# A fused attention and expert kernel: another order of jobs in the odd tile periods, and of SP's loads and padding

## The chip, the cores and the metric

The kernel runs on one core of a Trainium2 chip. The metric is the device time of one execution in microseconds, the median of several runs. The span is the time from the first to the last instruction of one profiled execution.

## What is computed

A transformer block on x of 8 x 256 x 288 (2048 tokens; the kernel receives 32 x 64 x 288 and a condition per sequence of 64 tokens). Cut to what matters:

```python
mod = silu(c) @ w_adaln + b_adaln                  # shifts, scales and gates, per sequence
h = modulate(layernorm(x), sh_msa, sc_msa)
q, k, v = split(h @ w_qkv + b_qkv)                 # 16 heads of 18
o = softmax(q @ k.T * 18 ** -0.5) @ v
x = x + g_msa * (o @ w_proj + b_proj)
xn = modulate(layernorm(x), sh_mlp, sc_mlp)
top2 of xn @ w_gate over 4 experts, softmax of the two logits as weights
moe = sum over the two experts of weight * (gelu(xn @ w1[e] + b1[e]) @ w2[e] + b2[e])
return x + g_mlp * moe
```

Attention runs within a sequence of 64 tokens (32 sequences).

## The kernel before

The 2048 tokens are 16 tiles of 128 rows, two sequences each. Each engine runs its own program, in order, and semaphores join them.

**Attention stage.** One period per tile, t = 0 to 15. Projections of queries and keys (jobs QK) are made for two tiles at once, so periods differ by parity: with u = t // 2 + 1, an even period makes QK(4u), QK(4u+1) and QK(4u+2), an odd one makes QK(4u+3), transposes the normalised rows of the next pair but one (T1(2u+2) and T1(2u+3)) and projects the values of the next pair (V(2u) and V(2u+1)). Every period also transposes the attention's output of its tile (OT(t)) and projects that of the tile before (PJ(t-1)). These jobs write banks 1 to 3 of PSUM in turn (`JOBS`, `BANK`, lines 325 and 326). `job` (line 1255) makes TensorE wait, before each of them, until the job three places earlier has been read (`wait_read(*issued[-4])`, line 1260).

The jobs' readers are: ScalarE copies T1 and OT to a high half, and VectorE makes the low half from the rest (`lo_of_x`, line 903, and `lo_of_o`, line 909; each is the lines 899 and 901 of `lo_of_tile`). T1 and OT count as read once VectorE is done. ScalarE alone reads QK and V. VectorE reads PJ (`residual`, line 941).

Softmax with a maximum subtracted: `max_scores(t)` makes the scores once in bf16 (line 1284), VectorE's `neg_max` reduces them (line 919), `move_max` transposes the maxima (line 1294), `add_max` adds them to the queries (line 927), `scores(t)` makes the scores again (line 1307), ScalarE's `softmax(t)` takes the exponential of tile t (line 736), `weigh_values(t)` multiplies with the values (PV, line 1321) and `normalise` divides by the sums (lines 935 to 939). `max_scores(t + 1)` waits for the exponential of tile t.

Router: `norm2(t-1)` (lines 959, 961), `gate(t-1)` (line 970) multiplies the rows with the four gate columns, ScalarE's `sum_logits(t-1)` (line 723) adds them up, at the end of ScalarE's period, so ahead of the next tile's exponential. In odd periods from t = 3 on, `select(w)` (line 982 and after) ranks the logits of two tiles, `count_places` (lines 1268 to 1272) counts on TensorE, `route(w)` (line 999 and after) computes the rows' places, and GpSimd scatters the rows of the pair to DRAM by expert (line 599). GpSimd also normalises the rows of tiles four and five ahead (lines 578 to 581).

VectorE's order in a period is in `period(t)` of its program (line 1038), TensorE's in its own (line 1325), ScalarE's in the loop at line 755.

**Expert stage.** Items of 256 rows, expert by expert; the number of items of each is read at run time. For each item TensorE transposes the rows (line 1205), multiplies with w1 (line 1405) and with w2 (line 1418), GpSimd gathers the sums so far (line 649) and scatters the new ones (line 655). SP loads the rows of the next item (`load_rows`, line 481) and the gates of this one (`load_gates`, line 485), the raw weights of the next expert (`load_w1`, `load_w2`; ScalarE rounds them at line 680), and writes zero rows behind each expert's last row (`write_padding`, line 494). `over_items` (line 359) runs the first items one by one with work between them and the rest in a loop. The first item's rows are loaded early, ahead of the last scatters, if the count of expert 0 after 12 tiles (`n_early`) is high enough.

## Time and profile before

| | us |
|---|---|
| median of three runs | 583.08 |
| the three runs | 576.75, 583.08, 586.86 |
| the profiled execution | 577.66 |
| its span | 575.9 |

| engine | busy us | share of the span |
|---|---|---|
| TensorE matmuls | 476.7 | 83% |
| VectorE | 335.2 | 58% |
| ScalarE | 252.1 | 44% |
| GpSimd | 198.3 | 34% |

Busy time is an average over stages. The attention stage lasts to about 286 us, the expert stage from there to the end. A row of the timeline gives an instruction or a merged group with its start, its duration, the engine, the line and, in brackets, how long the engine had idled just before and what ended that. The table by stretch gives each engine's busy time in a stretch, and the TensorE clock that was granted, as a share of 2.4 GHz.

### The profile page before, as it was taken

What the parts mean: (1) busy time and instruction counts of PE and PEld (TensorE: products, weight loads), DVE (VectorE), ACT (ScalarE), POOL (GpSimd) and SP (SyncE); (2) the same over time, 40 slices, a digit from 0 to 9 for tenths busy, and PEclk for the clock granted to TensorE, in tenths of its full rate; (3) what the DMA queues carried; (4) which work ended last, traced back from release to release, by engine and by line L of the source; (5) the groups of instructions that cost most, each with busy time, mean ns of one, the idle gap of its engine ahead of it and who ended that gap; (6) DMA issues with size and microseconds to landing.
All of it is one profiled execution on the core that took longest, in us unless ns stands there. A gap on an engine that the chain in (4) does not pass through costs nothing.

```text
span 575.9 us, 15444 instructions
## 1 busy us (share of the span) xinstructions
PE 476.7 (83%) x5568; PEld 447.8 (78%) x5568; DVE 335.2 (58%) x836; ACT 252.1 (44%) x576; POOL 198.3 (34%) x232
## 2 busy tenths in 40 slices
PE   0857979787979788873297998998999999999990
PEld 0137978787878787763196998997999999999990
DVE  5362476666757576877746555474674455544451
ACT  1014444444444444562265542774674444444440
POOL 6055033374544543034333232224333222223221
PEclk9958988798988889865589999997999999999996
DMA  8685103943523232354658152565222222232320
GB/s 285 219 185 115 45 2 102 298 111 112 126 95 84 94 83 96 84 202 162 213 189 317 37 178 84 169 198 173 73 61 77 72 83 87 85 87 79 87 73 7
DMA packets 36468, 71.00 MB, mean 123 GB/s; under 512 B 4203, under 2 KB 24813, under 8 KB 36410
## 3 DMA queue, kind: packets, MB, share of 16 engines
q1 hardware_dynamic: 28802, 47.94, 30.0%
q0 software_dynamic: 5872, 20.06, 9.6%
q10 hardware_dynamic: 1736, 2.23, 1.2%
q8 instruction: 36, 0.59, 0.4%
q14 instruction: 22, 0.18, 0.1%
HBM read 49.27 MB, written 21.68 MB: 123 GB/s over the span
## 4 chain that ended last, share of the span: by engine, by line
PE 63%; DVE 11%; issue 9%; DMA 6%; POOL 5%; SPq 2%; ACT 2%; DVEq 0%; POOLq 0%; ACTq 0%
PE ps L1418 20%; PE ps L1405 20%; PE ps L1180 12%; PE ps L1321 6%; POOL rows_scratch L599 2%; DMA w_ada_sb<-in_L_cond_b_adaln_dram 2%; PE ps L1205 2%; DVE y L961 1%; DMA rows_scratch<-pad_rows 1%; PE ps L1198 1%; DVE gated L970 1%; DVE y L959 1%; DMA xr<-rows_scratch 1%; PE ps L1284 1%; DMA rows_scratch<-y,places 1%
## 5 line engine op out<-in xcount | busy, mean ns | idle before, releaser
L1405 PE MATMUL ps<-xT,w1s 128*128 128x256 f32 (+1 forms) x1071 | 133.6, 287 | 9.6 <-issue 5.2
L1405 PEld LDWEIGHTS ps<-xT,w1s 128*128 128x128 f32 (+1 forms) x1071 | 131.8, 196 | 10.7 <-issue 5.9
L1418 PE MATMUL ps<-w2s,hs 128*128 128x288 f32 x918 | 127.5, 298 | 0.0
L1418 PEld LDWEIGHTS ps<-w2s,hs 128*128 128x128 f32 x918 | 123.3, 190 | 0.9 <-DVE hs L1131 0.6
L655 POOL DMA_INDIRECT out_dram<-y_out,item_to x34 | 40.0, 1175 | 167.1 <-DVE y_out L1150 152.6
L1131 DVE TENSOR_TENSOR hs<-h,hs 128x512 fp32r<-128x512 f32 (+1 forms) x85 | 52.5, 637 | 59.1 <-ACT hs L789 59.0
L1180 PE MATMUL ps<-h,wqk 128*128 128x256 f32 (+1 forms) x448 | 67.0, 307 | 16.7 <-DVE h L901 16.7
L1180 PEld LDWEIGHTS ps<-h,wqk 128*128 128x128 f32 (+1 forms) x448 | 62.0, 212 | 18.4 <-DVE ox L901 15.9
L788 ACT ACT_TABLE_LOAD x17 | 21.8, 1283 | 111.1 <-PE ps L1405 111.1
L599 POOL DMA_INDIRECT rows_scratch<-y,places x32 | 35.1, 1097 | 58.9 <-issue 58.9
L788 ACT ACTIVATE h<-ps 128x512 f32<-128x512 f32 (+1 forms) x85 | 47.6, 559 | 16.4 <-PE ps L1405 9.3
L649 POOL DMA_INDIRECT acc<-out_dram,next_w x34 | 41.5, 1221 | 27.6 <-issue 27.6
L789 ACT ACTIVATE hs<-ps 128x512 fp32r<-128x512 f32 (+1 forms) x85 | 47.6, 561 | 0.0
L1321 PEld LDWEIGHTS ps<-va,pT 64*64 64x64 f32 x1024 | 36.3, 152 | 8.2 <-issue 7.3
L1141 DVE TENSOR_TENSOR y_add<-ps,b_b 128x288 f32<-128x288 f32 x34 | 15.6, 457 | 46.5 <-PE ps L1418 46.4
L1321 PE MATMUL ps<-va,pT 64*64 64x19 f32 x1024 | 37.7, 221 | 5.4 <-issue 4.4
L723 ACT ACTIVATE gated<-gated 128x288 f32<-128x288 f32 x64 | 27.5, 431 | 23.4 <-DVE gated L970 23.3
L919 DVE TENSOR_REDUCE mpad<-ps 128x16 bf16<-128x1024 f32 x16 | 19.6, 1228 | 26.0 <-PE ps L1284 26.0
L587 POOL TENSOR_SCALAR rstd<-mv 128x1 f32<-128x1 f32 x16 | 3.7, 229 | 73.5 <-DVE mv L951 73.0
L1180 PE MATMUL ps<-wp,ox 128*128 128x288 f32 (+1 forms) x112 | 22.7, 351 | 7.1 <-DVE ox L901 7.1
L578 POOL TENSOR_SCALAR y<-x_sb,mv,rstd 128x288 f32<-128x288 f32 x14 | 19.3, 1378 | 20.6 <-DMA mods<-mods_scratch 20.3
L704 ACT ACTIVATE kT<-ps 128x512 f32<-128x512 f32 x16 | 9.6, 598 | 38.0 <-PE ps L1180 38.0
(178 smaller groups left out, 695.9 us busy)
## 6 DMA issues: line engine op xcount, KB each, us to landing
mods<-mods_scratch SPq DMA_DIRECT2D x16, 432.0 KB, 5.9
xr<-rows_scratch SPq DMA_DIRECT2D x18, 360.0 KB, 3.3
w_raw<-in_L_cond_w_dram SPq DMA_DIRECT2D x4, 1296.0 KB, 8.8
item_g<-rows_scratch SPq DMA_DIRECT2D x17, 288.0 KB, 4.3
mods<-mods_scratch SPq DMA_DIRECT2D x16, 288.0 KB, 6.2
w_raw<-in_L_cond_w_dram SPq DMA_DIRECT2D x4, 1152.0 KB
rows_scratch<-pad_rows SPq DMA_DIRECT2D x5, 648.0 KB, 6.9
x_sb<-in_x_dram SPq DMA_DIRECT2D x4, 576.0 KB, 15.2
```

The costliest lines, as they stand in the source:

```text
L599: nc.gpsimd.indirect_dma_start(rows_dram, bass.IndirectOffsetOnAxis(ap=places[:, choice, i, 0:1], axis=0), y2[:, i, :], None).then_inc(row ...
L649: nc.gpsimd.indirect_dma_start(acc[:, i, :], None, out_rows, bass.IndirectOffsetOnAxis(ap=next_w[:, i, E:E + 1].bitcast(I32), axis=0), bou ...
L655: nc.gpsimd.indirect_dma_start(out_rows, bass.IndirectOffsetOnAxis(ap=item_to[:, i:i + 1], axis=0), y_out[:, i, :], None, bounds_check=T - ...
L723: last = nc.scalar.activation(gated[:, e, :], gated[:, e, :], ACT.Copy, accum_out=logits[:, t % TPC, e:e + 1])
L788: nc.scalar.activation(h32[:, p % 2, 0:w], pair_slot(p), ACT.Gelu_apprx_tanh)
L789: nc.scalar.activation(hs[:, 0, 2 * p:2 * p + w // IR, :], pair_slot(p).rearrange("p (j t) -> p j t", t=IR), ACT.Gelu_apprx_tanh).then_inc ...
L919: V.tensor_reduce(mpad[:].rearrange("p g (i w) -> p g i w", w=HW)[:, :, :, HD], ps[:, 4:8, HG * N:2 * HG * N].rearrange("p i (g k) -> p g ...
L1131: V.tensor_tensor(lo, h32[:, p % 2, 0:w], hi, ALU.subtract).then_inc(h_ready, 1)
L1180: last = M(out_ap, stat(rows, a), mov(rows, b), start=(n == 0), stop=(n == len(PAIRS) - 1))
L1321: last = M(ps[rows, PV, VW * h:VW * (h + 1)], pT[rows, h % 4, h // 4, :], va[rows, t % TPC, h, :], start=True, stop=True)
L1405: last = M(unit_slot(j), w1s[e % 2][rows, a, j, :], xT[rows, b, :], start=(k == 0), stop=(k == len(PAIRS) - 1))
L1418: last = M(ps[:, 4 + i, 0:C], hs[:, a, j, rows], w2s[e % 2][:, b, j, :], start=(j == 0 and k == 0), stop=(j == HJ - 1 and k == 2))
```

## The change

In the odd periods the two transposes T1 and the maxima of the next tile go ahead of PJ and PV on TensorE, both V jobs go ahead of OT, and the ring of banks follows. VectorE takes neg_max first in every period, then in odd periods the first lo_of_x; select comes after normalise, the second lo_of_x after add_max, lo_of_o ahead of route, and gate last. In even periods lo_of_o goes ahead of gate. ScalarE follows the order of the jobs, with the exponential of the router's weights (`weigh_choice`) ahead of the first V job. On SP, the first item's early load needs 512 rows where it needed 256, the wait for the last scatter moves behind the load of the second item's rows, and the late padding (now from 768 rows of expert 0 on, before from 512) moves from between the first and the second item to between the second and the third; w2's load stays behind the first item.

```diff
--- before.py
+++ after.py
@@ -305,19 +305,13 @@
             jobs, even, u = [], t % 2 == 0, t // 2 + 1
             if u < NP:
                 jobs.append(("QK", 4 * u + (0 if even else 3)))
+            if not even and u + 1 < NP:
+                jobs += [("T1", 2 * u + 2), ("T1", 2 * u + 3)]
             if t > 0:
                 jobs.append(("PJ", t - 1))
-            if even and u < NP:
-                jobs += [("QK", 4 * u + 1), ("QK", 4 * u + 2)]
-            if not even and u < NP:
-                if u + 1 < NP:
-                    jobs.append(("T1", 2 * u + 2))
-                jobs.append(("V", 2 * u))
+            if u < NP:
+                jobs += [("QK", 4 * u + 1), ("QK", 4 * u + 2)] if even else [("V", 2 * u), ("V", 2 * u + 1)]
             jobs.append(("OT", t))
-            if not even and u < NP:
-                if u + 1 < NP:
-                    jobs.append(("T1", 2 * u + 3))
-                jobs.append(("V", 2 * u + 1))
             return jobs
 
         FIRST = ([("T1", 0), ("T1", 1)] + [("QK", j) for j in range(4)] + [("T1", 2), ("T1", 3), ("V", 0), ("V", 1)])
@@ -453,7 +447,7 @@
             n_early = sp.value_load(early[0:1, 0:1], min_val=0, max_val=T)
             sp.wait_ge(rows_sent, upto(NP - 2))
             sp.wait_ge(t1_done, upto(NT))
-            with sp.If(n_early >= IR):
+            with sp.If(n_early >= 2 * IR):
                 sp.dma_start(xr[:], rows_dram[0:IR, 0:XR].rearrange("(i p) c -> p i c", p=P)).then_inc(ld_rows, 16)
             sp.wait_ge(x2_ready, upto(NT))
             store_x2(slice(NT - TPC, NT))
@@ -485,9 +479,8 @@
                 sp.dma_start(item_g[:], rows_dram[bass.ds(row, IR), XR:XW].rearrange("(i p) c -> p i c", p=P)
                              ).then_inc(ld_item_g, 16)
 
-            sp.wait_ge(rows_sent, upto(NP))
-
             def write_padding():
+                sp.wait_ge(rows_sent, upto(NP))
                 for e in range(E):
 
                     for n in range(2 if e == E - 1 else 1):
@@ -496,13 +489,14 @@
                 sp.wait_ge(pads_out, 16 * (E + 1))
 
 
-            with sp.If(end[0] < 2 * IR):
+            with sp.If(end[0] < 3 * IR):
                 write_padding()
-            with sp.If(n_early < IR):
+            with sp.If(n_early < 2 * IR):
+                sp.wait_ge(rows_sent, upto(NP))
                 load_rows(row_of(0))
 
             def late_padding(first):
-                with sp.If(end[0] >= 2 * IR):
+                with sp.If(end[0] >= 3 * IR):
                     write_padding()
 
             def item(n):
@@ -510,13 +504,10 @@
                 wait_apart(sp, next_kept, upto(n + 1))
                 load_rows(row_of(n + 1))
                 wait_apart(sp, y_gate, upto(IT * n))
+                sp.wait_ge(rows_sent, upto(NP))
                 load_gates(row_of(n))
 
-            def after_first(first):
-                late_padding(first)
-                next_w2(0)
-
-            over_items(sp, counts, 0, item, after_first, lambda first: None, lambda first: next_w1(1))
+            over_items(sp, counts, 0, item, lambda first: next_w2(0), late_padding, lambda first: next_w1(1))
             over_items(sp, counts, 1, item, lambda first: next_w2(1), lambda first: None, lambda first: next_w1(2))
             over_items(sp, counts, 2, item, lambda first: next_w2(2))
             over_items(sp, counts, 3, item)
@@ -758,13 +749,13 @@
                     w1_hi(0)
                 if t == NT - 1:
                     w2_hi(0)
-                first, *others = [job for job in own_jobs(t) if job[0] in evict]
-                evict[first[0]](first[1])
-                if select_period(chosen) == t:
-                    weigh_choice(chosen)
-                    chosen += 1
-                for kind, n in others:
-                    evict[kind](n)
+                routed = select_period(chosen) == t
+                for kind, n in own_jobs(t):
+                    if routed and (kind, n) in (("V", t + 1), ("OT", t)):
+                        weigh_choice(chosen)
+                        chosen, routed = chosen + 1, False
+                    if kind in evict:
+                        evict[kind](n)
                 if t > 0:
                     sum_logits(t - 1)
             sum_logits(NT - 1)
@@ -1039,27 +1030,26 @@
 
                 u, even = t // 2 + 1, t % 2 == 0
                 chosen = [w for w in range(NP) if select_period(w) == t]
-                for w in chosen:
-                    select(w)
-                if even and t + 1 < NT:
+                if t + 1 < NT:
                     neg_max(t + 1)
+                if not even and u + 1 < NP:
+                    lo_of_x(2 * u + 2)
                 if t > 0:
                     residual(t - 1)
                 normalise(t)
-                if not even and t + 1 < NT:
-                    neg_max(t + 1)
-                    if u + 1 < NP:
-                        lo_of_x(2 * u + 2)
+                for w in chosen:
+                    select(w)
                 if t + 1 < NT:
                     add_max(t + 1)
+                if not even and u + 1 < NP:
+                    lo_of_x(2 * u + 3)
                 if t > 0:
                     norm2(t - 1)
-                    gate(t - 1)
+                lo_of_o(t)
                 for w in chosen:
                     route(w)
-                lo_of_o(t)
-                if not even and u + 1 < NP:
-                    lo_of_x(2 * u + 3)
+                if t > 0:
+                    gate(t - 1)
 
             dve.wait_ge(rstd1_ready, 1)
             norm1(2)
@@ -1343,22 +1333,21 @@
                 else:
                     if u < NP:
                         job("QK", 4 * u + 3)
+                    if u + 1 < NP:
+                        job("T1", 2 * u + 2)
+                        job("T1", 2 * u + 3)
+                    if t + 1 < NT:
+                        max_scores(t + 1)
                     job("PJ", t - 1)
                     weigh_values(t)
                     if t + 1 < NT:
-                        max_scores(t + 1)
-                        if u + 1 < NP:
-                            job("T1", 2 * u + 2)
                         job("V", 2 * u)
                         move_max(t + 1)
+                        job("V", 2 * u + 1)
                 job("OT", t)
                 for w in range(NP):
                     if select_period(w) == t:
                         count_places(w)
-                if not even and u < NP:
-                    if u + 1 < NP:
-                        job("T1", 2 * u + 3)
-                    job("V", 2 * u + 1)
 
             start_counts(pe, t1_done, qk_done, v_done, mx_done, mt_done, st_done, pv_done, ot_done, pj_done,
                          rt_done, t_done, s1_done, s2_done)
```

## Rows read from the trace of the kernel before

**Rows 1.** The page's line of TensorE's granted clock, in 40 equal slices (14.4 us each)
```profile
PEclk9958988798988889865589999997999999999996
```

**Rows 2.** Table by stretch: us; PE, PEld, DVE, ACT, POOL busy (x); clock; DMA; GB/s
```profile
165.20:192.90 27.70, 22.98 (x429) 21.35 (x429) 19.02 (x53) 12.65 (x38) 13.71 (x19) 0.88 0.31 92
```

**Rows 3.** Timeline, odd period 7: start, us, engine, line, out<-in, count [idle before <-releaser]
```profile
152.55 1.00 ACT L736 ACTIVATE pT<-ps 128x1024 f32<-128x1024 f32 x1
...
152.67 0.19 DVE L982 TENSOR_TENSOR r_gt<-logits 128x32 f32<-128x32 f32 x1 [1.25 <-ACT gated L723]
...
153.65 2.04 PE L1321 MATMUL ps<-va,pT 64*64 64x19 f32 x64 [0.91 <-issue]
...
154.02 0.46 DVE L945 TENSOR_TENSOR pj<-ps,mods 128x288 f32<-128x288 f32 x1
...
155.73 0.26 DVE L935 RECIPROCAL rden<-ps 128x16 f32<-128x16 f32 x1
...
156.62 1.22 DVE L919 TENSOR_REDUCE mpad<-ps 128x16 bf16<-128x1024 f32 x1
...
159.10 0.69 DVE L927 TENSOR_TENSOR qT<-qT,ps 128x512 f32<-128x512 f32 x1 [0.64 <-PE ps L1294]
...
159.71 0.51 DVE L959 SCALAR_TENSOR_TENSOR y<-x_sb,mv,mods 128x288 f32<-128x288 f32 x1
...
160.91 1.36 DVE L970 TENSOR_TENSOR gated<-gate_w,y 128x1152 f32<-128x1152 f32 x1
...
161.01 1.18 PE L1180 MATMUL ps<-wv,h 128*128 128x288 f32 x7
...
162.18 0.16 DVE L999 TENSOR_TENSOR r_pos<-ps,count 128x8 f32<-128x8 f32 x1
...
165.23 2.75 PE L1180 MATMUL ps<-h,wqk 128*128 128x256 f32 x14 [2.04 <-DVE h L901]
```

**Rows 4.** Timeline, even period 8, VectorE and ScalarE
```profile
168.68 1.23 DVE L919 TENSOR_REDUCE mpad<-ps 128x16 bf16<-128x1024 f32 x1 [3.60 <-PE ps L1284]
...
173.65 0.26 DVE L935 RECIPROCAL rden<-ps 128x16 f32<-128x16 f32 x1 [1.92 <-PE ps L1321]
...
176.66 0.55 ACT L680 ACTIVATE ox<-ps 128x256 fp32r<-128x256 f32 x2
...
176.75 1.74 DVE L970 TENSOR_TENSOR gated<-gate_w,y 128x1152 f32<-128x1152 f32 x1
...
178.42 0.41 DVE L899 TENSOR_TENSOR ox<-ps,ox 128x256 fp32r<-128x256 f32 x1
```

**Rows 5.** Timeline, end of period 13 and start of period 14
```profile
242.05 1.36 DVE L970 TENSOR_TENSOR gated<-gate_w,y 128x1152 f32<-128x1152 f32 x1
...
246.31 0.38 PE L1284 MATMUL ps<-kTb,qTb 32*64 32x64 bf16 x32 [3.23 <-ACT pT L736]
...
246.81 1.23 DVE L919 TENSOR_REDUCE mpad<-ps 128x16 bf16<-128x1024 f32 x1 [1.28 <-PE ps L1284]
...
247.75 3.55 PE L1321 MATMUL ps<-va,pT 64*64 64x19 f32 x64
```

**Rows 6.** Timeline, first items of the experts: SP, TensorE, ScalarE
```profile
296.43 5.78 SPq L494 DMA_DIRECT2D rows_scratch<-pad_rows  x5
...
309.97 0.38 SPq L481 DMA_DIRECT2D xr<-rows_scratch  x1
...
316.47 0.69 PE L1205 MATMUL ps<-ident,xr 128*128 128x128 f32 x2 [3.58 <-DMA xr<-rows_scratch]
...
317.66 8.25 PE L1418 MATMUL ps<-w2s,hs 128*128 128x288 f32 x54
...
333.65 7.40 PE L1418 MATMUL ps<-w2s,hs 128*128 128x288 f32 x54
...
358.21 7.58 PE L1405 MATMUL ps<-xT,w1s 128*128 128x256 f32 x63 [1.93 <-issue]
...
369.23 3.18 ACT L680 ACTIVATE w1s<-w_raw 128x2304 fp32r<-128x2304 f32 x2
```

## The prediction

> **What bounds the kernel now.** I read the page first. The row to see is TensorE's granted clock in 40 slices, which falls to 6, 5 and 5 tenths near the middle, where the attention stage ends, and sits at 7 to 9 through that stage [rows 1]. The experts after it run matmuls back to back. The table by stretch for one pair of tile periods (a routed odd one and the even one that goes with it, as in periods 8 and 9) gives 27.7 us, with VectorE busy 19.02 and TensorE 22.98 [rows 2]. Neither is full, so the pair is set by a loop through several engines. The timeline shows it, in an odd period [rows 3] and an even one [rows 4].
>
> I take VectorE's work as slots, from the start of one piece to the start of the next. Odd period [rows 3]: select 1.35 (152.67 to 154.02), residual 1.71 (to 155.73), normalise 0.89 (to 156.62), neg_max with the first lo_of_x 1.84 (to 158.46, which is the start of add_max less its wait of 0.64), add_max 0.61, norm2 1.20, gate 1.27, and route, lo_of_o and the second lo_of_x 2.90 (162.18 to 165.08, 0.15 ahead of the QK job): 11.8 together. lo_of_o and lo_of_x are the same two operations, L899 of 0.41 and L901, for which I take 0.72 with both [rows 4]; route is then 1.46. TensorE's first projection of the next tile waits 2.04 for the last of them (released by L901). Even period [rows 4]: neg_max and residual 2.90 (168.68 to 171.73, which is 173.65 less its wait of 1.92, without 0.15 idle between the two), normalise, add_max and norm2 3.10 (173.65 to 176.75), gate 1.67, lo_of_o 0.72: 8.4. That is 20.2 of slots per pair. The idle times are 1.25 ahead of select, 0.64 ahead of add_max, 3.60 ahead of the even neg_max, 1.92 ahead of normalise, and about 0.15: 7.56. The sum, 27.7, is the measured pair [rows 2]. **So per pair the time is VectorE's slots plus VectorE's waits, and the change has to be read as what it does to the waits**, since it takes no operation away.
>
> **Two facts decide those waits.** First, the softmax of a tile stands on ScalarE behind sum_logits of two tiles earlier, and that waits for VectorE's gate. The rows from period 13 into 14 show the chain bare: gate starts at 242.05, and the maxima's matmuls of the next tile wait 3.23 us for the exponential behind it and start at 246.31 [rows 5]. From gate's end (242.05 + 1.36 = 243.41) to them it is 2.90, and 3.40 to the neg_max that reads them (246.81). Second, a job of TensorE's three-bank ring waits until the job three places before it has been read.
>
> **The change part by part.**
> *No operation is added.* All moved instructions keep their rows' durations: T1, PJ, V and maxima jobs on TensorE, the same VectorE and ScalarE pieces. SP issues the same transfers.
>
> *Gate goes last on VectorE, behind lo_of_o and, in odd periods, behind route.* Before, 2.9 us of other work (route, lo_of_o, lo_of_x: 162.18 to 165.08) ran under the shadow of sum_logits and softmax. Now nothing is left to run there: gate's end, then 3.40 idle until neg_max, in both periods of a pair. That is 6.80 where before 1.25 + 3.60 = 4.85 stood: +1.95.
>
> *Even period.* lo_of_o now comes before gate, but its high half is ready only when ScalarE's copies of tile 8 end at 176.66 + 0.55 = 177.21, and norm2 ends at 176.75: a new wait of about 0.5. The waits 1.92 and 0.15 stay.
>
> *Odd period.* The next tile's maxima ahead of the projection: they wait for this tile's softmax, so they start when the value product did. neg_max, lo_of_x and residual (3.55) then run beside PJ (seven matmuls of the shape of the V job at 161.01, which took 1.18) and PV (2.04) [rows 3]. PJ has moved to the place where the ring makes it wait for the read of QK(4u+3), which ScalarE copies out after the softmax, about 1 us later (an estimate: two copies, as the ox copies' 0.55 for one pair of halves). Counted from neg_max's start, 0.4 + 1.2 + 2.0 = 3.6 against 3.55: a wait of 0.1. The 0.64 ahead of add_max goes, as V(2u) and the transposes of the maximum run during select. But V(2u+1) is now three places behind T1(2u+3), and so waits for the second lo_of_x, after add_max. From its end: V(2u+1) 1.2 [rows 3], OT 0.5 (three transposes, an estimate as less than half of that job), ScalarE's two copies 0.55 [rows 4], so 2.3 until lo_of_o can start. norm2 covers 1.20 of it. **New wait 1.1 to 1.2 ahead of lo_of_o.** Behind it stand route, gate, and through gate the next softmax.
>
> Sum of waits per pair: 6.80 + 0.15 + 1.92 + 0.5 + 0.1 + 1.2 = 10.7 against 7.56, so **+3.1**. The first projection of the next pair starts without its old wait, which gains nothing: the maxima behind it wait for the softmax.
>
> *How often.* Five full pairs (periods 2 to 11): 15.5. Period 1 lacks the lead-in wait, since VectorE is held by the statistics of tiles 8 to 15, and has select and route not yet: about +1.8. Period 12 is an even one (+1.0, lo_of_o's 0.5 to 0.7 and its wait). Period 13 has no T1, but gate slides behind select, lo_of_o and route there (1.35 + 0.72 + 1.46 = 3.5, less the wait of 0.64 ahead of add_max that goes, plus 0.1): +3.0. Period 14: lo_of_o ahead of gate, +0.7. Period 15: select falls behind PV, route gains gate's place: +0.6. Together **+22.6**.
>
> *A row on contention.* In the even period gate takes 1.74 against 1.36 in period 13 [rows 4, 5], because GpSimd works then. One slot later it meets less of that, 0.2 per pair at best, so about 1 us of gain over all; I leave it inside the range.
> The Trainium skill (SBUF — State Buffer, SBUF: two separate sides) says the port pair that VectorE and GpSimd share is an exclusive lock held for an instruction. By that rule the whole 0.38 would go where gate misses the lock, some 2 us of gain in six periods, and none where it starts one slot later into the next GpSimd operation.
>
> *Clock.* After an idle stretch TensorE is slow for a while: the QK job at 165.23, behind its wait of 2.04, took 2.75 us [rows 3], and in period 14, which has no projections of a next pair, PV took 3.55 against 2.04 [rows 5, 3]. TensorE will idle 3 us more per pair. Lower bound: nothing. Upper bound: PV slow in both periods (2 x 1.5) and 1 more for the smaller jobs beside it, about 4 per pair, 24 in all. The stretches nearest to the new ones are pairs with waits of 2 to 3.6 us, where only the first job or two are slow, so I take 0.8 per pair, **+5**.
>
> *SP.* Before, the padding (five transfers, 296.43 and 5.78 us of issue) and its landing stand ahead of the loads of the third item's rows; those go out at 309.97, and TensorE waits 3.58 for them at 316.47 [rows 6]. Now w2's load goes out long before, and the rows' load as soon as the second item has kept its columns, which I put at 307; landing took 6.5 with w2's load right ahead of it (309.97 to 316.47) and should take less. The padding follows it and lands while the second item computes, before the fourth block is asked for; if it did not, that block would come late by what is missing. Gain 3.6, and 0.7 of the value matmuls behind that wait, which took 8.25 against 7.40 two items on: **-4.3**. This needs expert 0 to have over 768 rows. It has four items: the fifth item's matmuls start at 358.21, and the weights two experts on are rounded right behind at 369.23 [rows 6], which happens after an expert's first item. So 769 to 1024. The early load of the first rows now needs 512 after 12 of 16 tiles; three quarters of 769 is 577.
> Moving the last rows' wait past the first item's load gains about 0.2, as an estimate, since no wait for that load stands in the rows.
>
> **Sum.** 22.6 + 5 - 4.3 = +23.3 on the profiled execution's 577.66: 601. The three runs had a median 5.4 above it and spread over 10, so for the median I add half of that: **604**.
>
> **Rivals.**
> 1. *The intended gain comes (faster).* The point: the pair is led by QK(4u) waiting for the second lo_of_x (2.04, [rows 3]). If the exponential were ready before that projection ends, each of six odd periods saves 2 to 3.4 us, with SP's 4.3 about 20: 560. It decides at gate ending 2.9 us or more ahead of the projection's end; I have gate after it. For: the wait is real. Against: [rows 5] show who is next.
> 2. *Balance (within 2%).* The waits for V(2u+1) and the softmax cost half of what I make them, because GpSimd, whose route comes earlier in VectorE's order than gate, was holding some periods: 11 + 0 - 4 on 583: 590.
> 3. *The clock stays at its lower level* through the stage, as in period 14 [rows 5]: 604 + 19 = 623. The granted clock reads 5 of 10 in a slice there [rows 1]. The Trainium skill (TensorE: Matmul & The Clock Gate, Part 1) says the same way round that the throttled state is the default and activity releases it; by that rule more idle means more slow stretches, and the trace agrees (PV 3.55 against 2.04).
> 4. *The early load falls away* (fewer than 512 early rows): the first item's rows then wait for the last scatter and then a load (up to 6.5 in [rows 6]), which I estimate at 10 us together: 614.
>
> **Numbers.** My forecast 0.62, balance 0.15, slow clock 0.12, no early load 0.04, faster 0.07. Of the forecast's own range (593 to 614) a little lies under 2%. Two per cent is about what a measurement of this kernel tells from no change. Range 588 to 621, leaving out the faster case and the far end of the slow clock. Faster by over 2% 0.07, within 2% 0.16, slower 0.77.
>
> **What would show it.** Right: VectorE's neg_max in odd and even periods idle about 3.4, released through maxima that wait for the exponential; TensorE's wv matmuls of the second V job released by VectorE L901; pairs near 31 us; no wait for xr in the third item. Wrong: neg_max idle under 2; pairs under 28; row transposes waiting for GpSimd's y (then GpSimd is late and its chain sets the pair); the first item starting behind an xr load.

## The result and the profile after

| | before | after |
|---|---|---|
| median of the runs, us | 584.17 (576.75 to 586.86, 4 runs) | 623.75 (621.99 to 625.62, 4 runs) |
| ratio, 95% interval | | 1.072 (1.061 to 1.083) |
| the profiled execution | 577.66 | 624.77 |
| its span | 575.9 | 623.0 |
| first matmul of the first expert starts at | 286.35 | 341.51 |
| from there to the end | 289.5 | 281.5 |

The ratios, here and below, compare the means of the runs near each kernel's fastest and leave out slower ones such as the 586.86, so they differ a little from the quotients of the medians. The kernel is 7% slower, and the time lies outside the range I had given (588 to 621). The attention stage grew by 55.2 us where I had 27.6 (22.6 and 5), the experts shrank by 8.0 where I had 4.3.

The page of after, TensorE's granted clock in 40 slices, beside which [rows 1] is to be held:

```profile
PEclk9968987785767868586555999999899999999997
```

From the eighth slice to the nineteenth (109 to 296 us) eight of the twelve slices have 5, 6 or 7, where [rows 1] has mostly 7 to 9 in its attention stage.

The table by stretch, one pair of periods of after (neg_max of tile 9 to neg_max of tile 11; columns: length, busy time and instructions of TensorE's matmuls (PE) and weight loads (PEld), VectorE (DVE), ScalarE (ACT) and GpSimd (POOL), granted clock, share of the DMA engines' time, GB/s):

```profile
195.40:230.52 35.12, 27.13 (x430) 25.22 (x431) 19.04 (x53) 12.44 (x38) 13.01 (x19) 0.74 0.25 74
```

Against [rows 2] VectorE has the same work (19.04 for 19.02) in 7.4 us more, and TensorE, which also has the same matmuls, is busy 27.13 where it was 22.98: several of the same instructions take longer. The granted clock is 0.74 for 0.88. (The level 1.0 is 2.4 GHz, 0.5 is 1.2.)

The waits of after (engine and line, for what; us in total, times, the longest):

```profile
DVE mpad L910 <- PE ps L1274: 56.0, 15, 4.8
ACT gated L714 <- DVE gated L961: 50.1, 16, 6.8
...
DVE rden L926 <- PE ps L1311: 33.7, 15, 3.7
...
PE ps L1274 <- ACT pT L727: 21.6, 7, 5.7
...
PE ps L1274 <- ACT qTb L696: 21.4, 7, 4.3
```

The same view of before:

```profile
DVE mpad L919 <- PE ps L1284: 26.0, 9, 4.9
ACT gated L723 <- DVE gated L970: 23.3, 14, 10.0
...
DVE rden L935 <- PE ps L1321: 17.6, 12, 2.5
```

VectorE now waits for the maxima's matmuls 15 times where it did 9 times, 56.0 us in all and 30 more than before. The maxima wait half of the time for the exponential (pT) and half for something that the prediction does not mention: qTb, a copy of a projection by ScalarE.

The timeline of after in that pair (start, duration, engine, line, what; in brackets the idle time ahead of it and what ended it):

```profile
195.25 2.05 PE L1170 MATMUL ps<-wp,ox 128*128 128x288 f32 x7
195.40 1.23 DVE L910 TENSOR_REDUCE mpad<-ps 128x16 bf16<-128x1024 f32 x1 [3.46 <-PE ps L1274]
...
197.10 2.40 PE L1170 MATMUL ps<-h,wqk 128*128 128x256 f32 x14
...
197.41 0.46 DVE L936 TENSOR_TENSOR pj<-ps,mods 128x288 f32<-128x288 f32 x1 [0.78 <-PE ps L1170]
...
199.43 2.04 PE L1311 MATMUL ps<-va,pT 64*64 64x19 f32 x64
...
201.52 0.26 DVE L926 RECIPROCAL rden<-ps 128x16 f32<-128x16 f32 x1 [2.45 <-PE ps L1311]
...
205.11 0.42 DVE L890 TENSOR_TENSOR ox<-ps,ox 128x256 fp32r<-128x256 f32 x1 [0.40 <-ACT ox L671]
...
205.87 1.36 DVE L961 TENSOR_TENSOR gated<-gate_w,y 128x1152 f32<-128x1152 f32 x1
...
208.97 1.00 ACT L727 ACTIVATE pT<-ps 128x1024 f32<-128x1024 f32 x1
209.88 0.58 ACT L695 ACTIVATE qT<-ps 128x512 f32<-128x512 f32 x1
210.35 0.59 ACT L696 ACTIVATE qTb<-ps 128x512 bf16<-128x512 f32 x1
...
210.99 0.38 PE L1274 MATMUL ps<-kTb,qTb 32*64 32x64 bf16 x32 [3.61 <-ACT qTb L696]
...
211.30 1.49 PE L1170 MATMUL ps<-wp,ox 128*128 128x288 f32 x7
...
211.50 1.23 DVE L910 TENSOR_REDUCE mpad<-ps 128x16 bf16<-128x1024 f32 x1 [4.28 <-PE ps L1274]
...
212.72 3.60 PE L1311 MATMUL ps<-va,pT 64*64 64x19 f32 x64
...
216.26 2.05 PE L1170 MATMUL ps<-wv,h 128*128 128x288 f32 x7
216.38 0.26 DVE L926 RECIPROCAL rden<-ps 128x16 f32<-128x16 f32 x1 [1.33 <-PE ps L1311]
...
218.80 0.69 DVE L918 TENSOR_TENSOR qT<-qT,ps 128x512 f32<-128x512 f32 x1 [0.21 <-PE ps L1284]
...
220.17 2.05 PE L1170 MATMUL ps<-wv,h 128*128 128x288 f32 x7 [1.41 <-DVE h L892]
...
223.47 0.42 DVE L890 TENSOR_TENSOR ox<-ps,ox 128x256 fp32r<-128x256 f32 x1 [2.25 <-ACT ox L671]
...
230.52 1.23 DVE L910 TENSOR_REDUCE mpad<-ps 128x16 bf16<-128x1024 f32 x1 [3.51 <-PE ps L1274]
```

VectorE's idle times in the pair, with the one ahead of 230.52 and without the one ahead of 195.40, are 0.78 + 2.45 + 0.40 + 4.28 + 1.33 + 0.21 + 2.25 + 3.51 = 15.2. I had 10.7, on VectorE's unchanged 20.2. The waits stand where I put them, and most of them are longer. PV takes 2.04 in the even period and 3.60 in the odd one. Both V jobs take 2.05; in [rows 3] the second took 1.18, but the first was slow before the change too:

```profile
156.58 2.03 PE L1180 MATMUL ps<-wv,h 128*128 128x288 f32 x7
```

The granted clock, taken from the traces over the stretches in which it holds one level, shows where the time went. In after it is 0.50 from 195 to 198 us, 1.00 from 199 to 212, and 0.50 again from 212 to 225. In before it is 0.50 only for 3 us at a time, 166 to 169 and 183 to 186, and 1.00 from 170 to 183. So the odd period of after spends some 13 us at the lower level.

The pairs in a row (neg_max of tiles 1, 3, ... 15), from the same view:

```
before        23.5  27.7  28.0  28.2  28.1  27.2  22.8
after         25.1  34.2  35.9  36.9  35.1  36.8  33.5
```

The five full pairs are 39.7 longer, the last 10.7, the first 1.6; ahead of them lie 2.0 and behind them 1.2. That is the 55.2. (The 2.0 are no effect of the change: in experiment 9, the same kernel, the first of these neg_max starts at 61.01 us, before at 61.26, in the profile of after at 63.24.)

In the experts, the third item's first matmuls, which waited 3.58 for their rows in [rows 6], wait for nothing now, and the padding's issue stands behind those rows' load:

```profile
361.36 0.37 SPq L475 DMA_DIRECT2D xr<-rows_scratch  x1
...
363.25 6.32 SPq L487 DMA_DIRECT2D rows_scratch<-pad_rows  x5
...
365.80 0.38 PE L1195 MATMUL ps<-ident,xr 128*128 128x128 f32 x2
```

### The profile page after: what moved, and what is told of

It reads as the page before. It is cut to its first block, busy times and chain, and to the rows that moved or that the text cites. A ratio compares the mean times of both kernels' runs of the same rounds, so it can differ in the third digit from the quotient of the medians.

```text
span 623.0 us, 15444 instructions
## 1 busy us (share of the span) xinstructions
PE 503.4 (81%) x5568; PEld 469.4 (75%) x5568; DVE 335.3 (54%) x836; ACT 250.4 (40%) x576; POOL 196.0 (31%) x232
## 3 DMA queue, kind: packets, MB, share of 16 engines
q1 hardware_dynamic: 28802, 47.94, 27.7%
## 4 chain that ended last, share of the span: by engine, by line
PE 69%; DVE 9%; ACT 8%; issue 6%; DMA 3%; POOL 2%; SPq 0%; ACTq 0%; DVEq 0%; POOLq 0%
PE ps L1394 21%; PE ps L1407 20%; PE ps L1170 15%; PE ps L1311 7%; ACT gated L714 3%; DVE gated L961 3%; DMA w_ada_sb<-in_L_cond_b_adaln_dram 2%; ACT pT L727 2%; PE ps L1195 2%; PE ps L1188 1%; ACT qTb L696 1%; ACT ox L671 1%; PE ps L1274 1%; PE ps L1196 1%; PE ps L1284 1%
## 5 line engine op out<-in xcount | busy, mean ns | idle before, releaser
L1394 PE MATMUL ps<-xT,w1s 128*128 128x256 f32 (+1 forms) x1071 | 131.2, 284 | 8.9 <-issue 4.5
L1394 PEld LDWEIGHTS ps<-xT,w1s 128*128 128x128 f32 (+1 forms) x1071 | 129.5, 193 | 9.8 <-issue 5.0
L1170 PE MATMUL ps<-h,wqk 128*128 128x256 f32 (+1 forms) x448 | 72.6, 324 | 1.5 <-DVE h L892 1.5
L1170 PEld LDWEIGHTS ps<-h,wqk 128*128 128x128 f32 (+1 forms) x448 | 67.8, 230 | 3.2 <-issue 1.9
L590 POOL DMA_INDIRECT rows_scratch<-y,places x32 | 36.8, 1149 | 75.9 <-issue 75.9
L1311 PEld LDWEIGHTS ps<-va,pT 64*64 64x64 f32 x1024 | 43.7, 179 | 5.8 <-issue 5.3
L1311 PE MATMUL ps<-va,pT 64*64 64x19 f32 x1024 | 45.4, 240 | 2.3 <-issue 2.3
L1274 PE MATMUL ps<-kTb,qTb 32*64 32x64 bf16 x512 | 7.0, 218 | 43.0 <-ACT pT L727 21.6
L1274 PEld LDWEIGHTS ps<-kTb,qTb 32*64 32x64 bf16 x512 | 5.2, 124 | 46.2 <-ACT qTb L696 23.1
L1170 PE MATMUL ps<-wv,h 128*128 128x288 f32 (+1 forms) x112 | 29.2, 426 | 10.1 <-DVE h L892 9.4
```

The costliest lines, as they stand in the source:

```text
L590: nc.gpsimd.indirect_dma_start(rows_dram, bass.IndirectOffsetOnAxis(ap=places[:, choice, i, 0:1], axis=0), y2[:, i, :], None).then_inc(row ...
L1170: last = M(out_ap, stat(rows, a), mov(rows, b), start=(n == 0), stop=(n == len(PAIRS) - 1))
L1311: last = M(ps[rows, PV, VW * h:VW * (h + 1)], pT[rows, h % 4, h // 4, :], va[rows, t % TPC, h, :], start=True, stop=True)
L1394: last = M(unit_slot(j), w1s[e % 2][rows, a, j, :], xT[rows, b, :], start=(k == 0), stop=(k == len(PAIRS) - 1))
```

## The experiments

Theories: **chain** (gate last, then sum_logits, exponential, maxima, neg_max, sets each period), **clock** (TensorE, idle for 3 to 4 us in each period, runs slow behind it, and that comes back as further waits), **ring** (V(2u+1) waits for the second lo_of_x), **copy** (odd maxima wait for ScalarE's copy of QK(4u+3)), **SP**. The rival to the first two is that some other engine, GpSimd above all, sets the pair. Ratios are to before in runs on the same chip, whose medians were 579.25 (experiments 1 to 4), 575.90 (5 to 8) and 579.44 (9 to 12). After itself ran beside experiments 9 to 12 only; where another experiment is compared with it, the figure is 623.75.

**1. The sums behind the exponential, on after.** ScalarE's sum_logits of two tiles earlier goes behind the exponential and the first copy, so that the exponential no longer stands behind gate.

```diff
+                for at, (kind, n) in enumerate(jobs):
+                    if at == 1 - (t >= NT - 2) and t > 1:
+                        sum_logits(t - 2)
...
-                if t > 0:
-                    sum_logits(t - 1)
```

> The changed kernel, with ScalarE's sum_logits(t-2) moved from ahead of the exponential of tile t to behind it and behind the first QK copy. If the changed kernel is slow because the exponential of each tile waits, through sum_logits, for VectorE's gate, which is now last, the idle time ahead of neg_max (3.5 to 4.3 us in every period of it) should fall below 2 and the time to 570 to 590. If the ring of banks or TensorE's lower clock is the main cause, the exponential comes earlier but the time stays above 605.

580.41 us (578.26 to 584.43), ratio 1.005 (1.001 to 1.009). One change on ScalarE, none on VectorE or TensorE, takes back 43 of the 623.75. The pairs are 34.0, 31.0, 30.7, 30.8 behind the second. VectorE's wait ahead of neg_max falls to between 0 and 0.9 in the even periods behind the first pair. In the odd ones it is still 1.2 to 2.5, so the "below 2" was missed in part. The chain is confirmed, and the next bound shows (timeline of experiment 1):

```profile
189.09 0.54 DVE L952 SCALAR_TENSOR_TENSOR y<-x_sb,mv,mods 128x288 f32<-128x288 f32 x1 [2.87 <-POOL rstd L579]
...
193.87 0.41 PE L1197 MATMUL ps<-ident,y 128*128 128x128 f32 x2 [3.69 <-POOL y L572]
...
203.77 2.05 PE L1172 MATMUL ps<-wv,h 128*128 128x288 f32 x7 [1.41 <-DVE h L894]
```

With the chain gone, GpSimd's statistics and rows come late. So GpSimd is the second bound; in after it is covered.

**2. Gate back, on after.** Gate returns ahead of route and lo_of_o, the rest stays.

```diff
                     norm2(t - 1)
-                lo_of_o(t)
+                    gate(t - 1)
                 for w in chosen:
                     route(w)
-                if t > 0:
-                    gate(t - 1)
+                lo_of_o(t)
```

> The changed kernel, with VectorE's gate back ahead of route and lo_of_o in every period. If gate's place at the end sets the exponential, it ends 2.2 us sooner in odd and 0.7 to 0.9 sooner in even periods, some 3 us per pair: 600 to 606. If the exponential's wait is mostly due to the later maxima (what precedes gate on VectorE), the gain is under 8 us: above 615.

590.06 us (588.25 to 596.44), ratio 1.027 (1.016 to 1.037): 33 less than after. It gains more than expected. Part of the reason shows in the waits: gate now runs where lo_of_o waited 2.25 us in odd periods, and in the odd period from 162.03 us on 0.36 and 0.23 are left of that. That the clock gives back the rest is likely (its mean is 0.868 in this execution, 0.848 in the one of after) but not separated here. neg_max still waits 3.65 in odd periods, and 1.4 to 2.4 in even ones.

**3. TensorE kept busy, on after.** 28 needless matmuls (128 x 128, bf16) ahead of T1(2u+3) in odd periods and ahead of PJ and the maxima in even ones, into a bank that the next job overwrites. This adds work and removes no wait; in even periods the maxima now also stand behind PJ's wait for its bank.

```diff
+                for _ in range(busy):
+                    M(ps[:, BANK[kind, n], 0:P], ident_b[:], ident_b[:], start=True, stop=True)
...
-                        job("PJ", t - 1)
+                        job("PJ", t - 1, 28, lambda: max_scores(t + 1) if t + 1 < NT else None)
...
-                        job("T1", 2 * u + 3)
+                        job("T1", 2 * u + 3, 28)
```

> The changed kernel, with 28 needless bf16 matmuls of 128 columns on TensorE ahead of each T1(2u+3) and ahead of the maxima in even periods, where TensorE idles about 3 to 3.6 us. If the part of the loss that the prediction missed is TensorE's lower clock behind its new idle stretches, PJ falls from 2.0 to 1.2, PV in odd periods from 3.5 to 2.0 and the QK job behind PJ below 2.2, some 3 us per pair: 600 to 608. If the clock does not lie on the path, the jobs get shorter but the time stays at 618 to 626; if the needless work delays the maxima, above 626.

611.11 us (609.37 to 615.61), ratio 1.061 (1.051 to 1.071): 12 less than after, short of what the clock theory wanted. The idle time was not filled, TensorE still waits 2.05 and 1.92 us ahead of the maxima. PJ is back at 1.18 to 1.25, but PV in the odd period still takes 2.96, the V jobs 2.05 and the QK job behind the even PJ 3.19, where 2.0 for PV and under 2.2 for QK were expected. Confirmed in sign, the size left to experiment 10.

**4. SP's part alone, on before.**

```diff
-            with sp.If(n_early >= IR):
+            with sp.If(n_early >= 2 * IR):
...
-            over_items(sp, counts, 0, item, after_first, lambda first: None, lambda first: next_w1(1))
+            over_items(sp, counts, 0, item, lambda first: next_w2(0), late_padding, lambda first: next_w1(1))
```

> The kernel before with SP's part of the change alone (early load from 512 rows on, last wait moved, padding behind the second item). The prediction says -4.3 (3.6 of waiting and 0.7 of slow matmuls); the two traces' expert stages differ by 8. Rival: nothing, if the padding delays a later load instead.

579.04 us (572.73 to 581.82, 10 runs), ratio 0.999 (0.994 to 1.004): no difference that can be measured. In its profile the experts take 284.0, 5.5 less than before, while the attention stage, whose program is the same, took 8 more (first expert matmul at 294.39). Whether the second has to do with the first stays open: one profile cannot say, with runs of before that spread over 10 us. That SP's part shortens the experts in this kernel too shows over all traces: from the first expert matmul to the end they take 287.3 to 290.2 us in the three with SP's old part (before, experiments 7 and 11) and 279.2 to 284.0 in the eleven with the new one.

**5. The second lo_of_x right behind the first, on after** (the ring).

```diff
                     lo_of_x(2 * u + 2)
+                    lo_of_x(2 * u + 3)
...
-                if not even and u + 1 < NP:
-                    lo_of_x(2 * u + 3)
```

> The changed kernel, with VectorE's second lo_of_x right behind the first in odd periods, ahead of residual, so that the ring of banks no longer holds V(2u+1) (1.41 us of waiting in its trace, and 2.25 us ahead of lo_of_o behind it). If the ring's wait is on the path, lo_of_o comes about 2 us sooner in six odd periods, while VectorE's 0.7 more ahead of normalise fits into its wait of 1.3 there: 10 to 13 us, 610 to 614. If the exponential's chain alone counts, under 3 us: 620 to 624.

617.49 us (616.16 to 618.23), ratio 1.069 (1.062 to 1.077). lo_of_o's wait falls from 2.25 to 0.54, the full pairs are 34.3, 34.2, 34.2, 34.1, 34.1 behind a first one of 32.6: the gain is 6 of the 10 to 14 expected. The even period's normalise now waits 3.30 for PV where it waited 2.45, so half of it was handed on.

**6. The copy of QK(4u+3) ahead of sums and exponential, on after** (the copy).

```diff
             for t in range(NT):
+                jobs = own_jobs(t)
+                if t % 2 == 1 and jobs[0][0] == "QK":
+                    evict["QK"](jobs.pop(0)[1])
+                if t > 1:
+                    sum_logits(t - 2)
                 softmax(t)
```

> The changed kernel, with ScalarE's copy of QK(4u+3) in odd periods ahead of sum_logits(t-2) and the exponential, in an idle time of it of 2.2 us. The maxima in odd periods then wait for the exponential alone: the idle ahead of neg_max should fall from 4.28 to 3.4, which is 0.9 in each of seven periods, 5 to 6 us: 617 to 619. If those maxima's wait for the QK copy is covered by PJ and the value product anyway: 622 to 624.

619.39 us (619.21 to 620.52), ratio 1.073 (1.065 to 1.080): 4 less than after, within what was expected. The odd neg_max waits 3.87 instead of 4.28, and not the 3.40 of the even one, as the copy now holds up the exponential by a part: in its trace gate ends at 202.86 us and the sums start at 203.37, behind the copy.

**7. SP as before, on after.** The edit of experiment 4, reversed.

> The changed kernel with SP's part as before. The prediction says 4.3 us slower than the changed kernel (628); the two traces' expert stages (289.5 and 281.5) would say 8 (632); the run of SP's part on the kernel before, which made no measurable difference, would say 622 to 625.

632.64 us (629.31 to 635.02), ratio 1.096 (1.087 to 1.105): SP's part is worth 9 us in the changed kernel, twice the 4.3 (against 623.34 and 623.75, which were not measured beside it; the traces' expert stages, 290.2 against 281.5 and 282.2, give 8 to 9 as well). The wait is back where [rows 6] has it (timeline of experiment 7):

```profile
368.63 0.69 PE L1198 MATMUL ps<-ident,xr 128*128 128x128 f32 x2 [3.05 <-DMA xr<-rows_scratch]
```

**8. The sums behind the exponential, on before**, with SP's part, select between the first lo_of_x and add_max, and in even periods lo_of_o ahead of gate.

```diff
+                for at, (kind, n) in enumerate(jobs):
+                    if at == min(1, len(jobs) - 1) and t > 1:
+                        sum_logits(t - 2)
...
+                if even:
+                    lo_of_o(t)
                 if t > 0:
                     gate(t - 1)
```

> The kernel before with SP's part of the change, sum_logits(t-2) behind the exponential and the first QK copy, select between the first lo_of_x and add_max, and lo_of_o ahead of gate in even periods only. By the chain gate, sums, exponential, this should free 1 to 2 us per pair against the kernel before: 565 to 575. If GpSimd's order (scatters, then the rows of tiles t+4 and t+5) becomes the bound, as its waits of 2.9 and 3.7 us in the run with the sums behind suggest, 578 to 585.

567.11 us (566.34 to 568.26), ratio 0.982 (0.975 to 0.989): 8.8 less than before. The run changes several things, and its profile does not give this gain to the chain. The experts take 281.5, 8.1 less than before, as with SP's part elsewhere. The five full pairs are 4.7 shorter together, about 0.9 each: select's 1.25 is gone, but neg_max in even periods still waits 2.9 to 4.1. The attention stage as a whole is 1.3 shorter (first expert matmul at 285.01). That the chain costs something in the kernel before is shown by experiment 11, from the other side.

**9. After, once more.**

> The changed kernel once more, unchanged, so that the runs beside it are compared on one chip. 619 to 626, pairs of 34 to 37 us.

623.34 us (622.40 to 627.84), ratio 1.080 (1.070 to 1.090). The pairs are 25.1, 34.1, 35.9, 35.1, 36.6, 35.1, 34.2, so those of the profile above are no accident.

**10. More of the needless matmuls**, 58 and 46 where experiment 3 had 28.

```diff
-                        job("PJ", t - 1, 28, lambda: max_scores(t + 1) if t + 1 < NT else None)
+                        job("PJ", t - 1, 46, lambda: max_scores(t + 1) if t + 1 < NT else None)
...
-                        job("T1", 2 * u + 3, 28)
+                        job("T1", 2 * u + 3, 58)
```

> The changed kernel with 58 instead of 28 needless matmuls ahead of T1(2u+3) and 46 instead of 28 ahead of the even maxima, so that TensorE stays busy until shortly before the exponential. If the clock's fall behind the idle stretches is what made PV (3.5) and the V jobs (2.05) slow, PV falls to 2.1 and the pair from 34.1, with 28 matmuls, to 32 or 33: 600 to 606. If the V jobs' and PV's durations do not follow the work ahead of them, the pair stays at 34 and the time at 609 to 613.

606.58 us (605.21 to 607.40), ratio 1.049 (1.040 to 1.057): 16.8 less than experiment 9 on the same chip, with 670 matmuls more. The table by stretch of one pair, and from its timeline VectorE's waits and a V job:

```profile
187.02:218.38 31.36, 27.57 (x534) 25.95 (x534) 18.51 (x54) 12.29 (x38) 12.71 (x19) 0.95 0.28 83
```

```profile
191.72 0.26 DVE L926 RECIPROCAL rden<-ps 128x16 f32<-128x16 f32 x1 [1.66 <-PE ps L1314]
195.31 0.42 DVE L890 TENSOR_TENSOR ox<-ps,ox 128x256 fp32r<-128x256 f32 x1 [1.03 <-ACT ox L671]
...
201.73 1.23 DVE L910 TENSOR_REDUCE mpad<-ps 128x16 bf16<-128x1024 f32 x1 [4.28 <-PE ps L1277]
...
204.62 1.19 PE L1170 MATMUL ps<-wv,h 128*128 128x288 f32 x7
...
211.44 0.42 DVE L890 TENSOR_TENSOR ox<-ps,ox 128x256 fp32r<-128x256 f32 x1 [1.61 <-ACT ox L671]
...
218.38 1.23 DVE L910 TENSOR_REDUCE mpad<-ps 128x16 bf16<-128x1024 f32 x1 [3.40 <-PE ps L1277]
```

The clock is 0.95, PV takes 2.04 in both periods, the first V job 1.19, and the pair 31.36. My 27.7 + 3.1 plus the 0.88 of the copy, which I had missed, is 31.7. The two are not quite alike, as the pair of before that my 27.7 comes from had a clock of 0.88. The pairs are 27.9, 31.8, 34.5, 32.0, 31.4, 31.9, 32.4: the first is 2.8 longer than in experiment 9, so there the needless work costs, and in the third PV was slow again (3.36).

**11. Gate last, on before**, and nothing else.

```diff
-                    gate(t - 1)
                 for w in chosen:
                     route(w)
...
+                if t > 0:
+                    gate(t - 1)
```

> The kernel before with VectorE's gate alone moved to the end of each period (behind route, lo_of_o and lo_of_x). By the chain gate, sums, exponential the even periods lose 0.9 and the odd ones little (gate then ends when the second lo_of_x ended before, and the maxima come 2.9 later, as behind the QK job before): +5 to +9, 581 to 588 against 576 to 580. If gate's place alone explains the loss of the whole change, +25 or more: above 600.

591.10 us (590.48 to 596.78), ratio 1.025 (1.015 to 1.035), 11.7 more than before, above the 5 to 9. The waits show the chain by itself: neg_max in even periods waits 3.40, select 1.88 (1.25 before), normalise 2.92 (1.92 before).

```profile
205.62 1.23 DVE L919 TENSOR_REDUCE mpad<-ps 128x16 bf16<-128x1024 f32 x1 [3.40 <-PE ps L1285]
```

**12. Experiment 8 and, in odd periods, lo_of_o and the second lo_of_x ahead of route.**

```diff
-                for w in chosen:
-                    route(w)
                 if not even:
                     lo_of_o(t)
                 if not even and u + 1 < NP:
                     lo_of_x(2 * u + 3)
+                for w in chosen:
+                    route(w)
```

> The run with the sums behind on the kernel before, with lo_of_o and the second lo_of_x ahead of route in odd periods, so that the QK job that waits for the latter starts 1.4 us sooner in six odd periods: 558 to 563. If GpSimd, whose scatters wait for route, becomes the bound, no gain or a loss: 566 to 572.

561.77 us (558.64 to 563.67), ratio 0.969 (0.960 to 0.978): faster than both kernels, with pairs near 26. Against before the experts are 6.4 shorter (SP's part) and the attention stage 7.6; neg_max in even periods waits 1.1 to 1.6 in the full pairs but the first of them, where it waits 2.49. Its table by stretch, and the largest wait left in the pair:

```profile
164.66:190.74 26.08, 23.08 (x432) 21.18 (x431) 18.89 (x54) 12.89 (x39) 13.76 (x19) 0.87 0.32 99
```

```profile
173.70 0.54 DVE L956 SCALAR_TENSOR_TENSOR y<-x_sb,mv,mods 128x288 f32<-128x288 f32 x1 [2.95 <-POOL rstd L585]
```

## Why the prediction was right in direction and wrong in size

**Right: no wait goes without another in its place.** "Per pair the time is VectorE's slots plus VectorE's waits" holds: 19.9 of slots (35.12 - 15.21) against my 20.2. Gate last in the period puts the chain bare in front of neg_max: 3.46 and 3.51 ahead of the neg_max of even periods against my 3.40, and experiments 1, 2 and 11 show it from three sides.

**Right: the ring.** TensorE's second V job is released by VectorE L892 (220.17) as forecast; experiment 5 moves it and gains 6 us. The wait that it puts ahead of lo_of_o is 2.25 where I had 1.1 to 1.2, as V and OT behind it are slow.

**Right in sign, too small: SP.** 4.3 forecast, 8.0 between the traces, 9 by experiment 7, nothing that the medians show in the kernel before (experiment 4). The first item's start to the second's fell from 18.95 (286.35 to 305.30) to 16.93 and the next from 20.45 to 15.43. The second is the 3.58 and the slow value matmuls that I had counted (8.25 to 7.65) and some 0.8 beside them. The first, 2.0, I had given 0.2: half of it is that item's own matmuls (10.26 to 9.26). Rival 4 did not come: the early load of the first rows goes out at 308.44 us in after.

**The step that failed: the clock.** "Only the first job or two are slow, so I take 0.8 per pair, +5" was the term that was mis-sized. The five full pairs grew by 39.7, 7.9 each: 3.1 are mine, 0.88 the missed copy, and 4.0 are left, where I had 0.8. Experiment 10 confirms the cause and most of the size without taking any wait out of the program: its five full pairs average 32.3 against 35.4 in experiment 9, so 3 of the 4 come back, and the kernel is 16.8 us faster for having more to do. That the last 1 is clock as well was not shown.

The even period went as I had put it: PJ and one QK job are slow (2.05 and 2.40), and the clock is back behind them. The odd one did not. There the clock stays at 0.50 for 13 us, over PV, both V jobs, OT and the scores. I took the pairs with one wait of 2 to 3.6 us as the nearest rows; nearer were those of period 14, PV 3.55 behind the bare chain [rows 5], as the change puts that chain in every period. The upper bound that I had put aside was about 4 per pair, the number that came, but that is partly luck: I had built it from PV slow in both periods, and it was slow in one of the two shown, with V, PJ, OT and the scores making up the rest.

Over all, the attention stage grew by 27.6 more than my 27.6. Of these the clock in the full pairs is 15.8 and the copy 4.4, the last pair 6.7, and the 2.0 ahead of the pairs are not the change's; what remains is 1.3 less than I had. The slow jobs also do not lie beside VectorE's work: in the odd period normalise waits for PV (1.33 after, 0 in experiment 10), add_max for the transposes of the maximum, lo_of_o for V and OT (2.25 against 1.61). The Trainium skill (TensorE: Matmul & The Clock Gate, HAM oscillation — how this bites in real kernels) describes a matmul kernel whose short bursts of matmuls each end in a wait for a transfer, so that every burst starts at the slow clock. The trace agrees in the even period, where PJ behind a wait of 2.56 took 2.05, and in the odd one only in part: there PJ, ahead of PV, took 1.49 behind a wait of 3.61, and the slow level came with PV, 3.60.

**Rival 3 in part.** Its number, 623, is what was measured, but not its story: the clock does not stay low through the stage. PV takes 2.04 in one period and 3.60 in the next, and the mean granted clock of the pair is 0.74, with stretches at 1.00 in it. I gave it 0.12 and left its far end out of the range.

**Missed: the copy.** The odd maxima read tile t+1's queries, which are QK(4u+3) of this period, and ScalarE copies them out behind the exponential. I used that copy for PJ's place in the ring and overlooked that the maxima wait for it too: 4.28 instead of 3.40. Experiment 6 takes a little less than half of this away by order alone (3.87).

**Too small: the last pair.** I had 4.0 for periods 12 and 13, measured were 10.7. In period 13 the new order puts neg_max of tile 14 behind the bare chain as well, 4.28 of wait where only select's 1.25 stood before; I had given that period-12 term 1.0. By my own rule it was 3.40 - 1.25 + 0.5 = 2.65. The even neg_max at its end waits 3.51 for 1.28, as forecast with the slid gate. What is left beyond these, about 4, are longer waits for matmuls (0.73, 2.36, 1.03, 1.81, 1.33), as in the full pairs; how this 4 divides between clock and order is open, as experiment 10 has no needless matmuls in the odd period there (its last pair is 32.4, that of experiment 9 34.2).

**Gate's own time.** Gate took 1.74 beside GpSimd's work in an even period [rows 4] and I counted at best 0.2 per pair; after, the longest of all sixteen is 1.44 and the one at 205.87 is 1.36. The Trainium skill (SBUF — State Buffer, SBUF: two separate sides) has the shared port pair as a lock for a whole instruction, and by that the 0.38 goes completely where gate misses it; for gate the trace agrees. The pair gained nothing by it, though: the first part of norm2 took 0.73 at 203.01 where it had taken 0.51 at 175.14, and VectorE's busy time in the pair is 19.04 for 19.02.

**The parts do not add up.** Taking one part out of after gives back 33 (gate), 43 (sums); gate last alone on before costs only 11.7. An explanation, argued from the waits and not tried by itself, is that each wait removed also returns some clock, and that each part only costs what the others have not hidden.

## What to carry to other kernels

Before an operation goes to the tail of an in-order engine, list who waits for it and what stands behind them: here one product on VectorE held sums, an exponential, maxima and the next period. Moving the waiting consumer can be worth more than moving the producer: in the changed kernel the sums behind the exponential gave 43 us, gate back in its place 33. In the kernel before, the orders of experiments 8 and 12 were 2 and 3% faster, but each holds several moves and SP's part. And when a change lengthens TensorE's idle stretches, price the matmuls behind them at their slow rows until a trace shows otherwise; a bound worked out for that is a candidate, not a formality.

## What was unexpected of the hardware

- Work that computes nothing made the kernel 2.7% faster (623.34 to 606.58), and the granted clock in a pair is 0.95 with it, 0.74 in the pair of after shown above.
- With the same matmuls in a pair in another order and with longer waits, TensorE's busy time grew from 22.98 to 27.13: PV takes 2.04 or 3.60 us, V 1.18 or 2.05, PJ 1.20 (experiment 10) or 2.05.
- The slow level need not start with the first job behind a wait: behind 3.61 us of idling PJ took 1.49, and then 0.50 was granted from 212 to 225 us, in which TensorE was busy for 11.6 us.
- A smaller dose helps in part: 28 matmuls at a time (364 in all, against 670) took 12 us off the kernel against 16.8, and 1.2 off a full pair against 3.0 (experiment 9 has 35.4); PV and V behind them stayed at 2.96 and 2.05.
